# A residual linear layer with LoRA: the first weight chunk in three loads, worked off tile by tile

## What was changed

The 768 columns of chunk 0 behind tile 0 are loaded as tiles 1 to 3 on SyncE's queue and tiles 4 to 6 on ScalarE's queue, and cast and subtracted in these two parts. TensorE does chunk 0 tile by tile, three passes for each, and waits for the low part of each load before the tiles of that load. Chunks 1 and later are worked as before.

```diff
+W0B_TILES = 4
+W0C = W0B_TILES * P
...
         @block.sync
-            sp.dma_start(w_raw[:, 0, P:EARLY_W], w_early[0, :, P:EARLY_W]).then_inc(w_landed[0], DMA)
+            sp.dma_start(w_raw[:, 0, P:W0C], w_early[0, :, P:W0C]).then_inc(w0b_landed, DMA)
...
         @block.scalar
             act.dma_start(x_raw[:, 0, S // 2:S], x_t[0, :, S // 2:S]).then_inc(x0_landed[1], DMA)
+            act.dma_start(w_raw[:, 0, W0C:EARLY_W], w_early[0, :, W0C:EARLY_W]).then_inc(w_landed[0], DMA)
...
+            act.wait_ge(w0b_landed, DMA)
+            nc.scalar.copy(w_hi[:, 0, P:W0C], w_raw[:, 0, P:W0C]).then_inc(hi_done, 1)
             act.wait_ge(w_landed[0], DMA)
-            nc.scalar.copy(w_hi[:, 0, P:EARLY_W], w_raw[:, 0, P:EARLY_W]).then_inc(hi_done, 1)
+            nc.scalar.copy(w_hi[:, 0, W0C:EARLY_W], w_raw[:, 0, W0C:EARLY_W]).then_inc(hi_done, 1)
...
         @block.vector
+            dve.wait_ge(hi_done, HI["w0b", 0])
+            nc.vector.tensor_tensor(w_lo[:, 0, P:W0C], w_raw[:, 0, P:W0C], w_hi[:, 0, P:W0C], ALU.subtract).then_inc(lo_done, 1)
             dve.wait_ge(hi_done, HI["w", 0])
-            nc.vector.tensor_tensor(w_lo[:, 0, P:EARLY_W], w_raw[:, 0, P:EARLY_W], w_hi[:, 0, P:EARLY_W],
+            nc.vector.tensor_tensor(w_lo[:, 0, W0C:EARLY_W], w_raw[:, 0, W0C:EARLY_W], w_hi[:, 0, W0C:EARLY_W],
                                     ALU.subtract).then_inc(lo_done, 1)
...
         @block.tensor
+            def tile_by_tile(first, last):
+                for n in range(first, last):
+                    for k in (HI_HI, LO_X, LO_W):
+                        done = early(n, 0, k)
+                return done
+
+            pe.wait_ge(x0_first_hi, 1)
+            pe.wait_ge(hi_done, HI["x", 0])
+            pe.wait_ge(lo_done, LO["w0a", 0])
+            tile_by_tile(0, 1)
+            pe.wait_ge(lo_done, LO["w0b", 0])
+            tile_by_tile(1, W0B_TILES)
+            pe.wait_ge(lo_done, LO["w", 0])
+            tile_by_tile(W0B_TILES, EARLY).then_inc(w_used, 1)
+
             h_next = 0
-            for c in range(CHUNKS - 1):
-                if c == 0:
-                    pe.wait_ge(x0_first_hi, 1)
-                    pe.wait_ge(hi_done, HI["x", 0])
-                    early(0, 0, HI_HI)
+            for c in range(1, CHUNKS - 1):
                 pe.wait_ge(hi_done, HI["w", c])
-                for n in range(1 if c == 0 else 0, EARLY):
+                for n in range(EARLY):
                     early(n, c, HI_HI)
```

More of the change, by code:

```diff
@@ L44 @@
 WARM, IDLE = 16, 256
-ROUNDED = [("w0a", 0), ("x", 0), ("w", 0)] + [p for c in range(1, CHUNKS) for p in (("x", c), ("w", c))]
+W0B_TILES = 4
+W0C = W0B_TILES * P
+ROUNDED = [("w0a", 0), ("x", 0), ("w0b", 0), ("w", 0)] + [p for c in range(1, CHUNKS) for p in (("x", c), ("w", c))]
 ROUNDED += [("w", i) for i in range(CHUNKS, PIECES)]
 HI = {piece: n + 1 for n, piece in enumerate(ROUNDED)}
-LOWERED = [("x", 0), ("w0a", 0), ("w", 0)] + ROUNDED[3:]
+LOWERED = [("x", 0), ("w0a", 0), ("w0b", 0), ("w", 0)] + ROUNDED[4:]
 LO = {piece: n + 1 for n, piece in enumerate(LOWERED)}
@@ L110, in build_program @@
         w0a_landed = sem("w0a_landed")
+        w0b_landed = sem("w0b_landed")
         w_landed = [sem(f"w_landed{i}") for i in range(RAW)]
```

## The computation

```python
result = jnp.einsum('bsd,od->bso', x, base_weight) + base_bias
A = lora_A_w[adapter_ids]
Bw = lora_B_w[adapter_ids]
h = jnp.einsum('bsd,brd->bsr', x, A)
result = result + jnp.einsum('bsr,bor->bso', h, Bw)
return x + result          # x (8, 512, 2048), base_weight (2048, 2048), rank 16
```

## Baseline

| | |
|---|---|
| median of 3 runs | 203.19 us (202.92 to 203.97) |
| profiled execution, its own time | 203.38 us |
| its span, slowest core (core 0) | 201.4 us |
| spans of the 8 cores | 198.7 to 201.4 us |
| TensorE busy | 191.6 us (95% of the span) |
| VectorE busy | 65.5 us (33%) |
| ScalarE busy | 47.0 us (23%) |
| GpSimd busy | 12.0 us (6%) |
| chain of waits, TensorE | 93% of the span |
| chain of waits, DMA | 4% of the span |

### Profiler output for the unedited kernel

One profiled execution on the slowest core, in us unless ns is written; L12 is line 12 of the kernel. 1 busy time (PEld: TensorE's weight loads), 2 busy tenths in 40 slices (PEclk: granted clock), 3 DMA queues, 4 the chain that ended last, 5 costly groups with the idle time before them and its releaser, 6 DMA issues.

```text
span 201.4 us, 2226 instructions; the slowest of 8 cores (198.7 to 201.4 us)
## 1 busy us (share of the span) xinstructions
PE 191.6 (95%) x832; PEld 158.3 (79%) x832; DVE 65.5 (33%) x76; ACT 47.0 (23%) x55; POOL 12.0 (6%) x27
## 2 busy tenths in 40 slices
PE   6189999999999999999999999999999999999993
PEld 6068888888888888888888888888888888888882
DVE  0267965322633222225562305050504123010101
ACT  3076862223512112223222111222222220000000
POOL 0030002000000000000430101010101001010100
PEclk9959999999999999999999999999999999999998
DMA  3899999994323222320574715324100101010101
GB/s 77 237 334 307 334 327 324 315 315 170 107 105 104 104 104 102 94 102 18 181 282 112 214 48 155 106 97 167 52 0 0 52 3 52 0 52 0 55 0 52
DMA packets 9354, 26.50 MB, mean 132 GB/s; under 512 B 1296, under 2 KB 1952, under 8 KB 9216
## 3 DMA queue, kind: packets, MB, share of 16 engines
q1 hardware_dynamic: 7488, 20.97, 32.4%
q0 software_dynamic: 1424, 5.12, 7.2%
q10 hardware_dynamic: 432, 0.26, 0.4%
HBM read 22.16 MB, written 4.19 MB: 131 GB/s over the span
## 4 chain that ended last, share of the span: by engine, by line
PE 93%; DMA 4%; ACT 0%; SPq 0%; issue 0%; DVE 0%; DVEq 0%; ACTq 0%
PE bank L301 88%; DMA w_raw<-w_early 4%; PE bank L310 2%; PE bank L309 2%; PE bank L313 2%; ACT w_hi L208 0%; DVE stage L234 0%; SPq L159 0%; DVEq L79 0%; SPq L158 0%; DVEq L290 0%; DVEq L289 0%; ACTq L207 0%
## 5 line engine op out<-in xcount | busy, mean ns | idle before, releaser
L301 PE MATMUL bank<-x_hi,w_hi 128*128 128x512 f32 x256 | 86.6, 395 | 5.1 <-ACT w_hi L208 3.6
L301 PE MATMUL bank<-x_lo,w_hi 128*128 128x512 f32 x256 | 86.1, 394 | 0.0
L301 PE MATMUL bank<-x_hi,w_lo 128*128 128x512 f32 x256 | 85.0, 389 | 0.0
L301 PEld LDWEIGHTS bank<-x_hi,w_hi 128*128 128x128 f32 x256 | 48.7, 191 | 15.7 <-issue 5.6
L220 ACT CAST w_hi<-w_raw 128x1024 fp32r<-128x1024 f32 (+1 forms) x33 | 33.0, 1001 | 105.7 <-PE bank L301 100.0
L301 PEld LDWEIGHTS bank<-x_lo,w_hi 128*128 128x128 f32 x256 | 49.0, 192 | 10.4
L301 PEld LDWEIGHTS bank<-x_hi,w_lo 128*128 128x128 f32 x256 | 48.0, 188 | 10.0
L276 DVE TENSOR_TENSOR w_lo<-w_raw,w_hi 128x1024 fp32r<-128x1024 f32 (+1 forms) x33 | 37.8, 1162 | 42.1 <-ACT w_hi L220 42.0
L234 DVE SCALAR_TENSOR_TENSOR stage<-bank,bias_sb,x_raw 128x512 f32<-128x512 f32 (+1 forms) x17 | 11.9, 717 | 77.3 <-PE bank L301 74.3
L193 POOL DMA_DIRECT2D out_t<-stage x15 | 8.2, 545 | 149.5 <-DVE stage L234 148.7
L256 DVE TENSOR_TENSOR x_lo<-x_raw,x_hi 128x512 fp32r<-128x512 f32 x15 | 10.3, 685 | 0.0
(11 more groups left out here) (27 smaller groups left out, 14.6 us busy)
## 6 DMA issues: line engine op xcount, KB each, us to landing
w_raw<-w_late SPq DMA_DIRECT2D x18, 512.0 KB, 4.5
w_raw<-w_early SPq DMA_DIRECT2D x15, 448.0 KB, 11.8
x_raw<-x_t SPq DMA_DIRECT2D x15, 256.0 KB, 12.2
out_t<-stage POOLq DMA_DIRECT2D x15, 256.0 KB, 2.6
w_raw<-w_early SPq DMA_DIRECT2D x1, 384.0 KB, 7.9
x_raw<-x_t ACTq DMA_DIRECT2D x1, 128.0 KB, 2.4
x_raw<-x_t SPq DMA_DIRECT2D x1, 128.0 KB, 4.7
out_t<-stage SPq DMA_DIRECT2D x1, 128.0 KB, 1.7
```

The costliest lines, as they stand in the source:

```text
L301: return pe.matmul(banks[n % BANKS][:], ws[:, i % RING, col * P:(col + 1) * P], xs[:, c, :], start=start, stop=stop)
```

## Timing with the edit

About level: a run takes 0.3% less time than it did.

The changed kernel takes 203.0 us (median of 20 runs, 202.17 to 204.26), the kernel before 203.5 us in the same comparison (20 runs, 202.92 to 204.33): ratio 0.997, 95% interval 0.9956 to 0.9984. It is faster, by 0.3% instead of the 1% that was forecast: within 0.5% of the kernel before, the outcome that was given a chance of 0.25.

The account below looks back on a forecast made before the run. The first weight chunk was taken as the bound: restart at 9.4, 18 matmuls of 0.2235 and 2.5 us of clock loss put chunk 1 at 15.9 against 17.92, gaining 2.0 us. Predicted 201.2 us, range 199.0 to 203.0.

Parts of the forecast that it names:

- That chunk 0 bounds the kernel here and that time won ahead of chunk 1 reaches the end: Start of the kernel: the first weight chunk bounds it; TensorE is never short of work from chunk 1 on.
- The extra 3.2 us of landing should shrink to about half: First late load of chunk 0: landing behind the first half of x near 8.2 instead of just before 9.94 us.
- Cast and subtraction of half the width, 0.5 us each: Between landing and restart: each takes 0.5 us, from 0.83 and 0.96 at full width; TensorE restarts near 9.4 us.
- Two matmuls fewer behind the restart, 0.45 us: TensorE before chunk 1: tile 0 has done all three passes, leaving 18 matmuls instead of 20, worth 0.45 us.
- That the clock falls and costs 2.5 us: TensorE from restart to chunk 1: idling around tile 0 again brings the half clock, a loss of 2.5 us kept.
- That a shorter gap would keep the clock up: TensorE around tile 0: shorter gaps might avoid the half clock, winning up to 2.5 us more, giving 198.7 us.
- the 15.9 of the sum: Start of chunk 1 on TensorE: 9.4 + 18 × 0.2235 + 2.5 = 15.9 against 17.92 us, a gain of 2.0 us.
- the second queue takes bandwidth from the first: Loads of chunk 0: first half lands at 10.5 or later, time about 203.5 to 204 us; chance of slower 0.09.

## Review

### Why the prediction had the direction right and the size wrong

The main cause: the end of chunk 0's load on the slowest core is set by the loads of chunk 1 and later that run beside it, far more than by its own size or queue, and the change left these in place. Holding them back until chunk 0 had landed took the kernel before, with nothing else changed, to 0.9882 of its time (0.9847 to 0.9917), about 2.2 us; the change with them in place took 0.997, about 0.5 us; both together 0.9883. With the hold alone the last core's late cast started at 7.64 us instead of 9.94. That the change came out faster at all is no proof of its reasoning: the 0.5 us is a quarter of the forecast gain, and the runs don't separate what it is made of.

- **That chunk 0 bounds the kernel here and that time won ahead of chunk 1 reaches the end: right.** With the later loads held back in the kernel before, the slowest core came to chunk 1 at 15.81 us instead of 17.92, and the time fell by 2.2 us. From the start of chunk 1 to the end took 183.5 to 183.6 us on each of the 16 cores of the two traces, before and after.
- **"The extra 3.2 us of landing should shrink to about half": this step failed.** It took the delay of the load behind the first half of x for a cost of its bytes, so that tiles 1 to 3 would be there near 8.2 us. On the slowest core their cast started at 9.19 us. The other half, forecast near 10, was there first, near 6.7. With that half not loaded at all the time was still 0.998 of the kernel before (0.9957 to 1.0003). The row that misled was a true one (384 KB in 7.9 us, the 128 KB ahead of it in 4.7), but it doesn't say what else moved in those 3.2 us.
- **What stood in its place.** In the trace of the changed kernel one core of each pair of neighbours moves 344 to 381 GB/s between 6.5 and 7.5 us, the other 48 to 66. The fast one is already loading chunk 1, the slow one lacks the end of chunk 0: core 3 had moved 99 GB/s over its first 7 us, 0.69 MB of the 0.72 MB of chunk 0, and the last packet of tiles 1 to 3 ended only at 8.37 us. In the kernel before, the slowest core had moved 1.36 MB by 9.4 us with its chunk 0 not yet complete, so some 0.64 MB of its own later loads had gone beside it. The change helped the early cores most (core 2 reached chunk 1 at 13.75 us). The kernel waits for the slowest core, and that one gained 0.4 us.
- **Cast and subtraction of half the width, 0.5 us each: right** (0.51 and 0.56 us), but with the gaps between them the restart came 1.32 us behind the start of the cast, 0.2 us more than the sum had. Before, TensorE restarted 0.97 us behind it (mean of the cores 9.73 against 8.76, and 9.94 to 10.91 on the slowest).
- **Two matmuls fewer behind the restart, 0.45 us: right in kind.** With tile 0's three passes as the only change the kernel took 0.9981 (0.9963 to 0.9998), and from the restart to chunk 1 the cores took 6.15 us in the mean instead of 6.67. On the slowest core of the change a longer stretch at half clock hid it.
- **That the clock falls and costs 2.5 us: right in kind.** On the slowest core 18 matmuls took from 10.51 to 17.55, 7.04 us, where the full pace of 0.2235 us would take 4.0: 3.0 us lost. That a shorter gap would keep the clock up isn't borne out: with the later loads held in the kernel before, one core idled 1.89 us ahead of its restart and went on near full pace (20 matmuls in 4.65 us), another 1.71 us and took 7.35. What decides it stays open.

So on the slowest core chunk 1 began at 17.55 instead of the 15.9 of the sum: 0.9 us of it is the landing, 0.2 the gaps around cast and subtraction, 0.5 the longer stretch at half clock. The way in which the forecast saw it fail (the second queue takes bandwidth from the first) isn't borne out either: with both parts on one queue the ratio was 0.9974 (0.9946 to 1.0001).

The Trainium skill, in "DMA: Bandwidth & Descriptors", section "Rules for kernel authors", says that spreading loads over issuing queues doesn't help bandwidth, as all run on the same 16 engines. That one-queue run agrees: no difference from two queues that its interval can show.

Left open: whether a core's own later loads or its neighbour's matter more. The hold took away both. The packets point to the core's own in the kernel before (0.64 MB beside the end of chunk 0 on the slowest core) and to the neighbour in the changed kernel (0.02 MB of its own), but no run holds back one core alone. Open too is a smaller share of the adapter's one-line load, 128 packets of 8 B that are under way beside chunk 0: with it issued later the last core's late cast came 0.8 us (change) and 0.9 us (kernel before) earlier in one trace each, and a wait further on hid what that was worth in time.

### What to carry to other kernels

When the first load decides the start, ask what else is in flight before cutting it up: put the loads of the next stage behind its landing, if that stage has slack, and look at all cores in the same microsecond, not only at the slowest. A landing time divided by bytes is a rate only where the load had the engines to itself. A load moved to a later place must be followed to its users: with the adapter's one-line load put behind chunk 2 the kernels took 0.9 and 1.1% longer than the kernel before, through a gather that stood behind it.

### What the runs showed of the hardware that was not expected

- Two neighbouring cores of the changed kernel moved very unequal amounts between 6.5 and 7.5 us: 381 and 60 GB/s, 360 and 48, 344 and 53, 368 and 66, in sum 397 to 441. In the kernel before the pairs were nearer to even in that microsecond (226 and 348 to 253 and 243). The Trainium skill, in "HBM Reference", section "Specifications (TRN2)", says that the two cores of a pair share 716 GB/s and gives about 358 to each. The trace doesn't show the even share here, nor a pair at its limit; the measured split decides, and what makes it so is not known from these runs.
- Even with the later loads held back chunk 0 came slowly: every core of the kernel before then moved 102 to 103 GB/s over the first 7 us, which is the 0.72 MB of chunk 0. The first packet came at 2.1 us, so from there it is nearly 150 GB/s, where core 0 of the kernel without the hold moved 323 GB/s between 12 and 16 us.
- The granted clock of an execution can read 1.00 over a stretch in which the matmuls start 0.43 us apart instead of 0.23, so that the pace has to be looked at beside it. With the later loads held in the kernel before it read 1.00 for a core that did 10 matmuls between 8.5 and 10.5 us and for one that did 5.
